# A GELU recurrence beside expert products: no stops between segments, experts in 14 steps, LayerNorm inside the steps

## The edit

The four loops over segments become one loop over the 1024 steps on each engine. An expert takes 14 steps where it took 16; its parts keep their places (gate products at 0 to 3, up at 4 to 7, down at 10 to 13, additions on DVE at 12 to 15), so its last two additions fall into the first two steps of the next expert. From step 226 of a segment on, DVE takes the next segment's LayerNorm, one small operation after each step's `h2`; PE transposes one tile each in steps 245 to 248, DVE copies them to `nxT` in steps 248 to 251, and the first input products come in steps 252 to 255. Every other input product takes a step of its own without an expert product, and there it stands in for the three `spare` products. POOL has no work left: additions go straight to `x` with weights read from `comb`, and beta is added by DVE.

```diff
-    SLOT = RING // WR
-    ROUNDS = SEG // RING
+    SLOT = 14
     GATE, TANH, UP, GATED, HIDDEN, DOWN, ADD = 0, 2, 4, 3, 7, 10, 12
...
+    LN_STATS = SLOT * E0 + ADD + 4 - SLOT
+    LN_NORM = LN_STATS + 4 + MOMENTS
+    LN_TURN, LN_COPY, LN_INPUT = LN_NORM + 1, LN_NORM + 4, SEG - 4
...
+    def place(q, at):
+
+        u, i = (q - at) // SLOT, (q - at) % SLOT
+        return (u, i) if 0 <= u < E0 and i < 4 else None
...
+    def busy(q):
+        return any(place(q, at) for at in (GATE, UP, DOWN))
+
+    FEED = {}
+    for c in range(SEGS):
+        for h in range(SEG // HALF):
+            own_steps = range(HALF * h + 2, HALF * h + HALF)
+            if h == SEG // HALF - 1:
+                free = range(LN_INPUT, SEG) if c + 1 < SEGS else ()
+            else:
+                free = [q for q in own_steps if c == SEGS - 1 or not busy(q)][:4]
+            for n, q in enumerate(free):
+                FEED[SEG * c + q] = (h + 1, n)
...
         @block.tensor
...
-            def inputs(k, par, t0):
-
-                for bank, col in ((par, 0), (1 - par, GUESS)):
-                    nc.tensor.matmul(ps[4 + 2 * k + bank][:, col:col + HALF], wABC[:, 1, :],
...
+            def feed(half, n):
+
+                par, early = n // 2, n % 2
+                bank = 4 + 2 * (half % 2) + (par + early) % 2
+                if half % (SEG // HALF) == 0 and n == 0:
+                    pe.wait_ge(nxT_done, 4 * (half // (SEG // HALF)) + 4)
+                nc.tensor.matmul(ps[bank][:, GUESS * early:GUESS * early + HALF], wABC[:, 1, :],
...
+            def expert_product(c, q):
+
+                gate, up, down = (place(q, at) for at in (GATE, UP, DOWN))
+                if gate or up:
+                    u, i = gate or up
+                    n = E0 * c + u
+                    if gate and i == 0:
+                        pe.wait_ge(ld_w[u % WR], 16 * (n // WR + 1))
+                    if gate and i in (0, 2):
+
+                        pe.wait_ge(added, 4 * n + 2 + i)
...
+            for t in range(T):
+                c, q, s = t // SEG, t % SEG, t % RING
+                prev = (s - 1) % RING
+                z = full(s)
+                pe.wait_ge(h1_done, t + 1)
+                nc.tensor.matmul(z, A12[:, 1, :], h1[:, prev, :], start=False, stop=True, skip_group_check=True)
+                nc.tensor.matmul(z, A12[:, 0, :], h1[:, prev, :], start=False, stop=True, skip_group_check=True)
+                if t not in FEED:
                     spare(s, 1)
...
+                if t in FEED:
+                    half, n = FEED[t]
+                    feed(c * (SEG // HALF) + half, n)
+                elif c == SEGS - 1 or not busy(q):
+                    spare(s, 2)
+                if c < SEGS - 1:
+                    expert_product(c, q)
+                    if LN_TURN <= q < LN_TURN + 4:
+                        i = q - LN_TURN
+                        pe.wait_ge(nx_done, 4 * c + 4 + i + 1)
+                        nc.tensor.transpose(ps[i][:, 0:P], nx[:, i, :], ident[:]).then_inc(nxT_ps, 1)
...
         @block.vector
...
+                if add_at:
+                    u, i = add_at
+                    tile = seg_tiles(c + 1)[i]
+                    ve.wait_ge(down_ps, 4 * (E0 * c + u) + 2 * (i // 2) + 2 + 4 * WR)
+                    nc.vector.scalar_tensor_tensor(out=x[:, tile, :], in0=ps[i // 2][:, P * (i % 2):P * (i % 2) + P],
+                                                   scalar=comb[:, tile, u:u + 1], in1=x[:, tile, :],
                                                    op0=ALU.mult, op1=ALU.add).then_inc(added, 1)
...
+            def norm_step(c, q):
+
+                before, tiles = c * (MOMENTS + 1), seg_tiles(c + 1)
+                if q == LN_STATS:
+                    ve.wait_ge(added, 4 * E0 * (c + 1) + 4)
+                if LN_STATS <= q < LN_STATS + 4:
+                    ins = nc.vector.bn_stats(stats4[:, q - LN_STATS, :], x[:, tiles[q - LN_STATS], :])
...
+                elif LN_STATS + 4 <= q < LN_NORM:
+                    k = q - LN_STATS - 4
+                    ve.wait_ge(ln_done, before + k + 1)
+                    moments_step(nc, k, stats4, small4).then_inc(ln_done, 1)
+                elif LN_NORM <= q < LN_NORM + 4:
...
+                elif LN_COPY <= q < LN_COPY + 4:
+                    i = q - LN_COPY
+                    ve.wait_ge(nxT_ps, 4 * c + 4 + i + 1)
+                    nc.vector.tensor_copy(nxT[:, i // 2, P * (i % 2):P * (i % 2) + P], ps[i][:, 0:P]).then_inc(nxT_done, 1)
...
+            for t in range(T):
+                c, q, s = t // SEG, t % SEG, t % RING
+                ve.wait_ge(hf_done, t + 1)
+                nc.vector.tensor_tensor(h2[:, s, :], hall[:, :, t], h1[:, s, :], ALU.subtract).then_inc(h2_done, 1)
+                if c < SEGS - 1:
+                    expert_step(c, q)
+                    norm_step(c, q)
+                    beta_step(c, q)
```

More of the change, by code:

```diff
@@ L632, in gelu_recurrence @@
     hall = sb("c_hall", [P, B, T])
-    xc = sb("c_xc", [P, 4, D])
-    cc = sb("c_cc", [P, 4, E0])
     hq = sb("c_hq", [P, RING, B], F16)
     nx = sb("c_nx", [P, 4, D])
-    nxT = sb("c_nxT", [P, B, SEG + RING])
+    nxT = sb("c_nxT", [P, B, SEG + B])
     stats4 = sb("c_stats4", [P, 4, 6])
@@ L645, in gelu_recurrence @@
     ld_a, ld_w = sem("c_lda"), [sem(f"c_ld_w{j}") for j in range(WR)]
-    dve, nx_done, nxT_ps, nxT_done, xc_in = (sem("c_" + n) for n in ("dve", "nx", "nxT_ps", "nxT", "xc"))
-    zero, split, h1_done, hf_done, h2_done, z_ps = (sem("c_" + n) for n in
-                                                         ("zero", "split", "h1", "hf", "h2", "z"))
+    dve, nx_done, nxT_ps, nxT_done = (sem("c_" + n) for n in ("dve", "nx", "nxT_ps", "nxT"))
+    split, h1_done, hf_done, h2_done, z_ps = (sem("c_" + n) for n in ("split", "h1", "hf", "h2", "z"))
+    ln_done = sem("c_ln")
     gate_ps, up_ps, down_ps, th_done, gated, hid_done, added = (sem("c_" + n) for n in
@@ L653, in gelu_recurrence @@
     xnv = xn[:].rearrange("p (b c q) d -> p c b q d", b=B, q=SEG // P)
-    cv = comb[:].rearrange("p (b c q) e -> p c b q e", b=B, q=SEG // P)
-    pairs = lambda t: t[:].rearrange("p (b q) d -> p b q d", b=B)
     F_PRODUCT, F_STATS = 0, 5
@@ L663, in gelu_recurrence @@
     assert F_NORM2 + 4 <= RING
-    GUESSED = tuple(range(SEGS))
-    EARLY = [SEG * c + s for c in GUESSED for s in range(SEG)]
+    LN_STATS = SLOT * E0 + ADD + 4 - SLOT
+    LN_NORM = LN_STATS + 4 + MOMENTS
+    LN_TURN, LN_COPY, LN_INPUT = LN_NORM + 1, LN_NORM + 4, SEG - 4
+    assert LN_COPY + 4 <= LN_INPUT
+    def place(q, at):
+        u, i = (q - at) // SLOT, (q - at) % SLOT
+        return (u, i) if 0 <= u < E0 and i < 4 else None
+    BETA_AT = [SLOT * u + 11 for u in range(4)]
+    def busy(q):
[10 more added lines that the diff above has]
+                FEED[SEG * c + q] = (h + 1, n)
+    assert len(FEED) == 4 * (SEGS * SEG // HALF - 1)
     def at(s):
@@ L676, in gelu_recurrence @@
     GUESS = 64
[L678 to L688, removed]
     with nc.Block() as block:
@@ L717, in _ @@
             nc.scalar.preload_act_table(ACT.Gelu)
[L719 to L765, removed]
+            act.wait_ge(nxT_ps, 4)
@@ new lines, in _ @@
+            nc.scalar.copy(nxT[:, :, 0:SEG], ps[0][:].rearrange("p (b t) -> p b t", b=B)).then_inc(nxT_done, 4)
+            for t in range(T):
+                c, q, s = t // SEG, t % SEG, t % RING
+                act.wait_ge(guess_ps, t + 1)
+                nc.scalar.activation(h1[:, s, :], guess(s), ACT.Gelu, scale=1.0 / ZSCALE).then_inc(h1_done, 1)
+                act.wait_ge(z_ps, t + 1)
+                nc.scalar.activation(hall[:, :, t], full(s), ACT.Gelu, scale=1.0 / ZSCALE).then_inc(hf_done, 1)
+                if t + 1 < T:
+                    nc.scalar.activation(hq[:, s, :], full(s), ACT.Gelu, scale=1.0 / ZSCALE).then_inc(hq_done, 1)
+                gate = place(q, TANH) if c < SEGS - 1 else None
+                if gate and gate[1] in (0, 2):
+                    u, k = gate[0], gate[1] // 2
+                    act.wait_ge(gate_ps, 4 * (E0 * c + u) + 2 * k + 2)
+                    nc.scalar.activation(th[:, 2 * k:2 * k + 2, :].rearrange("p i c -> p (i c)"), ps[k][:, 0:2 * P],
+                                         ACT.Tanh, scale=0.5).then_inc(th_done, 2)
@@ L767, in _ @@
         @block.tensor
         def _(pe):
-            pe.wait_ge(zero, 2)
             pe.wait_ge(split, 1)
-            def inputs(k, par, t0):
-                for bank, col in ((par, 0), (1 - par, GUESS)):
-                    nc.tensor.matmul(ps[4 + 2 * k + bank][:, col:col + HALF], wABC[:, 1, :],
-                                     nxT[:].rearrange("p b t -> p t b")[:, bass.ds(t0, HALF // 2, step=2), :],
-                                     start=(par == 0), stop=True, skip_group_check=True)
+            def feed(half, n):
[4 more added lines that the diff above has]
+                nc.tensor.matmul(ps[bank][:, GUESS * early:GUESS * early + HALF], wABC[:, 1, :],
```

(153 more changed lines are left out.)

## What the kernel has to compute

```python
x = L0_attn_x
x = x + _L0_attn_ref(_layernorm(x), ...)      # gated recurrence
x = x + _L0_ffn_ref(_layernorm(x), ...)       # experts
x = x + _L1_attn_ref(_layernorm(x), ...)      # GELU recurrence
x = x + _L1_ffn_ref(_layernorm(x), ...)       # attention and experts

def _L0_ffn_ref(...):
    ...
    h = jnp.einsum('td,edf->etf', x, gate_w)
    u = jnp.einsum('td,edf->etf', x, up_w)
    y = jnp.einsum('etf,efd->etd', jax.nn.silu(h) * u, down_w)
    routed = jnp.einsum('etd,te->td', y, combine)
    ...

def _L1_attn_ref(x, A, B, C, gamma, beta):
    ...
    Bu = jnp.einsum('bti,hi->bth', x, B)

    def step(h, bu_t):
        h_new = jax.nn.gelu(h @ A.T + bu_t, approximate=False)
        y_t = h_new @ C.T
        return (h_new, y_t)
    ...
    _, ys = jax.lax.scan(step, h0, jnp.swapaxes(Bu, 0, 1))
    out = jnp.swapaxes(ys, 0, 1)
    mean = jnp.mean(out, axis=-1, keepdims=True)
    var = jnp.var(out, axis=-1, keepdims=True)
    return (out - mean) * jax.lax.rsqrt(var + LN_EPS) * gamma + beta
```

## The kernel as it stood

| what | value |
|---|---|
| median of three runs | 1501.77 us |
| the profiled execution's own time | 1501.92 us |
| its span in the trace | 1500.1 us |
| mean granted clock of PE over the span | 0.942 of full |
| PE busy | 1336.5 us (89%) |
| DVE busy | 903.1 us (60%) |
| ACT busy | 790.0 us (53%) |
| POOL busy | 86.0 us (6%) |
| nxT copies of ACT, four | first at 240.5 us, last at 774.7 us |

### Its profile

How to read it: one execution, slowest core, us unless ns; L and a number is a source line. 1 busy time by engine, 2 the same in 40 slices (tenths; PEclk the granted TensorE clock), 3 DMA queues, 4 the chain that set the end, 5 groups by cost and what they waited for, 6 DMA issues and landing times. The chain is left out here.

```text
span 1500.1 us, 33112 instructions
## 1 busy us (share of the span) xinstructions
PE 1336.5 (89%) x12360; PEld 872.4 (58%) x12360; DVE 903.1 (60%) x2810; ACT 790.0 (53%) x3896; POOL 86.0 (6%) x144
## 2 busy tenths in 40 slices
PE   5786597999989998999989999798888888889999
PEld 3455365888878886888866666423333333225776
DVE  6896895455545545454444442788988898822333
ACT  3101123666546664556645555368787887864442
POOL 0351000000000000000000000400000000000000
PEclk9996797999979998899989999899999999967999
DMA  1001021001100000000000000000000000000001
GB/s 50 0 1 33 0 63 36 23 17 27 41 16 23 18 23 18 17 21 20 12 2 2 2 2 2 16 0 2 2 1 2 2 1 2 1 1 1 21 14 36
DMA packets 19128, 21.36 MB, mean 14 GB/s; under 512 B 3800, under 2 KB 17696, under 8 KB 18976
## 3 DMA queue, kind: packets, MB, share of 16 engines
q1 hardware_dynamic: 18144, 18.56, 4.3%
q10 hardware_dynamic: 832, 0.79, 0.2%
HBM read 18.29 MB, written 1.05 MB: 13 GB/s over the span
## 5 line engine op out<-in xcount | busy, mean ns | idle before, releaser
L782 PE MATMUL banks<-c_A 128*128 128x256 f16 x1920 | 428.3, 273 | 0.0
L967 DVE TENSOR_TENSOR c_h<-c_hall,c_h 128x2 f16<-128x2 f32 x1024 | 164.5, 161 | 374.8 <-ACT c_hall L735 374.8
L731 ACT ACTIVATE c_h<-banks 128x2 f16<-128x2 f32 x1024 | 176.4, 172 | 289.5 <-PE banks L829 289.5
L1440 DVE TENSOR_REDUCE d_mx<-banks 128x2 f32<-128x1024 f32 x256 | 302.2, 1220 | 41.0 <-PE banks L1327 35.6
L1193 ACT ACTIVATE d_ex<-banks 128x512 f32<-128x512 f32 x512 | 265.1, 605 | 62.5 <-PE banks L1352 62.5
L798 PE MATMUL banks<-xT,wt 128*128 128x128 f32 x768 | 186.7, 326 | 0.0
L832 PE MATMUL banks<-c_h,c_A 128*128 128x2 f16 x1024 | 180.3, 176 | 0.0
L829 PE MATMUL banks<-c_hq,c_A 128*128 128x2 f16 x1023 | 180.1, 176 | 0.0
L1352 PE MATMUL banks<-d_qm,d_rows 32*128 32x512 bf16 x512 | 135.6, 396 | 48.9 <-ACT d_ex L1193 40.9
L823 PE MATMUL banks<-c_h,c_A 128*128 128x2 f16 x1024 | 177.4, 173 | 0.0
L735 ACT ACTIVATE c_hall<-banks 128x2 f32<-128x2 f32 x1024 | 177.0, 173 | 0.0
(11 more groups left out here) (248 smaller groups left out, 1729.2 us busy)
## 6 DMA issues: line engine op xcount, KB each, us to landing
wt<-in_moe SPq DMA_DIRECT2D x64, 192.0 KB, 2.4
e_wt<-in_moe SPq DMA_DIRECT2D x8, 256.0 KB, 2.7
x<-in_x SPq DMA_DIRECT2D x4, 256.0 KB, 4.5
out_dram<-x SPq DMA_DIRECT2D x4, 256.0 KB, 2.3
d_sel<-in_sel SPq DMA_DIRECT2D x1, 768.0 KB, 5.7
wo_rep<-in_WoT ACTq DMA_DIRECT2D x8, 64.0 KB, 4.8
b_wsh<-in_moe SPq DMA_DIRECT2D x2, 192.0 KB, 3.6
ident<-in_ident ACTq DMA_DIRECT2D x1, 64.0 KB, 2.7
```

Of the source, the lines that this page charges most:

```text
L731: nc.scalar.activation(h1[:, s, :], guess(s), ACT.Gelu, scale=1.0 / ZSCALE).then_inc(h1_done, 1)
L782: nc.tensor.matmul(ps[6 - 2 * (s // HALF)][:, 2 * P:4 * P], A12[:, 0, :], A12[:].rearrange("p k d -> p (k d)"), start=False, stop=True, sk ...
L1440: nc.vector.tensor_reduce(mx[:, g % 2, kh, tile, 2 * heads:2 * heads + 2], banks[:, pair(use):pair(use) + 2, :], AX, ALU.max).then_inc(pai ...
```

## Forecast, written ahead of the run

The prediction took the ring of one step (GELU on ACT, remainder on DVE, last product on PE) as the bound: 1502 - 46 + 21 = 1477 us, given as 1475 because waits may cost less, 8 times in 10 between 1455 and 1488.

## Measured

The edit cost 7.1% of the run time.

The kernel became slower: 1606.24 us, the median of four runs (1598.02 to 1614.35), against 1496.87 us before (four runs, 1489.68 to 1501.82). The ratio is 1.0712, with a 95% interval of 1.0664 to 1.076. Ratios here leave out executions more than 1.5% above a kernel's fastest; where a kernel scatters wider than that, all its times are listed.

What follows compares the result with a forecast made beforehand.

Steps and rivals of the forecast that it cites:

- a step time read at the full clock: Undisturbed ring of GELU, remainder and last product in the recurrence: 0.64 us a step, expert product or not.
- case "slower": Late gate product turns every expert step PE-bound: 0.6 us for each of 96 waits, 1514 us; slower by over 1%: 0.02.
- the gate product's waits: Gate product waits for DVE's addition, about 0.25 us late, 0.08 hidden: 0.17 us lost twice per expert, 16 us.
- the three stops with their slow steps: Stops in the recurrence, clock at half, some steps to get it back: 35 us, which the change removes.
- the paired input products: Paired input products in the recurrence make steps 0.649 instead of 0.638 us: about 11 us, which the change removes.
- the slow start: Start of the recurrence: the remaining 3 us of the 49 beyond the undisturbed steps, which stays.
- new waits: Costs given back in the recurrence: gate product 16 us, transposes and first input products 4, doubled-up products 1; 21 us.

## Review

### Why the prediction was wrong

**Main cause of the outcome.** The change lets each input product stand in for three `spare` products, 372 in all: products of 128x256 f16 whose results nobody reads. They compute nothing, but they held TensorE at its full clock. Without them the granted clock beside the experts was 0.50 in most of the stretch, the mean over the span fell from 0.942 to 0.796, and a step took 0.90 us instead of 0.65. With nothing but these products put back the kernel took 1484.6 to 1532.63 us instead of 1606.24. With PE kept busy just ahead of step 0 as well it took 1475.66 us, 1.2% less than the kernel before beside it. With PE kept busy there but the 372 products left out it took 1613.63 us: that pair differs in these products alone, and its profiled recurrences took 678.1 and 813.2 us. The kernel before depends on such products too. When only the pairs of them beside its experts were left out, it did not get the full clock in any segment with experts, and took 1676.81 us instead of 1499.57.

**The step that failed.** The prediction took a step time read at the full clock, 0.64 us, for all steps of the new kernel, and saw the clock only as something that the stops cost and that their removal gives back. The diff's lines that drop the `spare` products got no term in its sum, which is a cost of nothing. They cost 138.7 us: 816.8 us for the changed kernel's 1024 steps against 678.1 with these products kept and a warm start. The case "slower" was built on the gate product's waits (1514 us) instead.

**What PE's busy share hid.** At the half level PE was recorded busy all the time: 98.00 of 98.00 us between 310 and 408 us. A busy row doesn't mean that the clock is granted. The Trainium skill, page "TensorE: Matmul & The Clock Gate", section "What's actually happening", says that "the default state is throttled, and activity releases the throttle". The traces agree as to the direction: ahead of the recurrence of the kernel before PE stands idle from 230 us on and the granted clock is 0.50 from 234 us, and with more products in the free steps the clock is full. The same page of the Trainium skill, section "Why this matters for your kernels", gives as a rule that PE must be spared idle gaps. This case goes further: between 310 and 408 us there was no idle gap in PE's records, and the clock still stayed at half.

**What was right.** Of the 49 us that the recurrence took beyond 0.638 us a step, the prediction put 35 down to the three stops with their slow steps, 11 to the paired input products and 3 to the slow start. The start times of the steps in the trace of before give about 34, 11 (0.36 us for each of 31 pairs) and 3. It said that the first two come off the path and about 21 us of new waits come on, so the 1024 steps would take 702 - 46 + 21 = 677 us, or 674 without the slow start. With the clock held from the start they took 678.1 us. That the kernel then took 1475.66 us where 1475 had been forecast is partly luck. Its profiled execution gained 23.9 us in the recurrence, began it 4.0 us later because of the burst, and was 10.1 us shorter behind it, where the code is the same. Against the kernel before on the same chip (1496.5 us) it gained 20.8 us, where 27 had been forecast.

**The gate product's wait.** It was put at 0.17 us, twice an expert, 16 us in all. With the additions one step earlier the 224 steps beside a segment's experts took 144 us instead of 150 at the full clock, which is 0.19 us a wait and 18 in all. The size was nearly right and the working wasn't: the product was to come 0.25 us late (the prediction's own terms, 0.43 - 0.22, give 0.21) and the step to hide 0.08 of it. In the changed kernel's trace it came 0.32 us late, so the step hides 0.13. The feared case, in which the wait drags the steps after it along, did not come: the two steps that wait took 0.83 and 0.77 us in that trace, and the steps behind each 0.64 to 0.67 us.

**The cold start.** The prediction said that the slow start of the recurrence, 3 us, stays. It grew: the kernel before had its full clock 10 us after step 0, while with experts of 14 steps and all `spare` products kept the half level lasted for 191 steps in one profiled execution, 57 us lost, and for 62 us in another with the additions earlier. That a burst ahead of step 0 removes the slow stretch was shown; why the clock comes up late is open. The 16-step order has four steps in 16 with three `spare` products, the 14-step order two in 14. The traces offer another reason. Of the free steps (those without an expert product) between the experts of a segment, only 64, 65, 190 and 191 carry no input product in the 14-step order, and in every trace of it the clock rose beside the experts right behind one of these two pairs and nowhere else, though not behind each of them: in the execution with 191 slow steps it stayed down behind 64 and 65. Neither reason was tried by itself.

### What to carry to other kernels

A product whose result nobody reads may be what the clock hangs on. Before a change takes such work away, or trades wide f16 products for short f32 ones, find a stretch of the trace in which it is already missing and read the granted clock there; where none exists, price the change at both levels of the clock. Holding the full clock took less than getting it, so an order of work that holds it can still need a dense start, here 18 products of 128x256 f32, most of them in time in which PE waited anyway. And where a step of a ring gives up its slack, let the consumer stand one whole step behind its producer: that was worth 0.19 us a time.

### What the runs showed of the hardware

- The granted clock of TensorE stayed at 0.50 for 98 us on end with PE recorded busy throughout, and from 230 to 971 us, over three segments with the stops between them, in the kernel before without its pairs. Two steps in the middle of a segment, with three 128x256 f16 products each and no input product, were followed by the full clock, for 10 us.
- One 128x256 f16 product in each input step, instead of none, made the full stretches 126 us long instead of 10.
- Twelve products of 128x256 f32, 5.42 us of them, while PE waited for the first LayerNorm did not keep the full clock up to the recurrence: it fell at 240 us. Six more right ahead of step 0 were followed by the full clock at 246.9 us.
- What follows the recurrence, with the same code in all kernels, took 554.8 us in the profile of before, but 540.1 after, 541.3 for the kernel before without its pairs, and 544.7 to 553.8 in the other five. The trace of before shows the granted clock at 0.57 and 0.70 in the 50 us from 1325 us on, in which PE is busy 85% of the time. So 15 us of difference between two single profiles there say nothing about a change ahead of it.
